# Preparation of an attention and feed-forward kernel: constant products between TensorE's stages, two banks for the first queries, and another order of VectorE's low parts, last maximum and rounding

### What does this kernel compute?

```
xn = _layernorm(x, axis=-1)
x = x + attention(xn, ...) + ffn(xn, w1, b1, w2, b2)

def attention(x, ...):                      # x is xn
    kv_c = x @ W_kv_down                    # 64 latents
    q_c  = x @ W_q_down                     # 192 ranks
    k = [kv_c @ W_k_nope, rope(kv_c @ W_k_rope)];  v = kv_c @ W_v
    q = [q_c @ W_q_nope,  rope(q_c @ W_q_rope)]
    attn = softmax(causal(q k^T * scale));  return (attn v) @ W_o

def _quant_per_tensor(x):
    scale = jnp.maximum(jnp.max(jnp.abs(x)) / QMAX, EPS)
    q = jnp.clip(jnp.round(x / scale), -QMAX, QMAX).astype(jnp.int8)
```

### What does the change do?

1. TensorE gets 38 more constant products, in six places: 4 ahead of `keys(0)`, 6 behind it, 10 ahead of `keys(1)`, 8 behind it, 4 behind `join_weights(1)` (all into bank 7), and 6 behind `join_weights(2)` (bank 5).
2. `BANK_OF[1]` and `BANK_OF[3]` are 4: the second chunk of each of the first two queries goes to bank 4, which `turn_weights` uses too, so `turn_weights(2)` and `(3)` wait for the query that was there, and the chunk waits for ScalarE's copy of the weights. ScalarE reads chunk 0 of entry 0 ahead of `keys_high(1)` and chunk 1 behind it.
3. TensorE does `turn_weights(2)` and `down(2)` ahead of `spread_rows`, which stood ahead of both.
4. VectorE does `xt_low(2)` and `xt_low(3)` ahead of the last part's maximum, `down_low(2)` ahead of reading the spread maximum, and all four `round_part` behind `down_low(3)`: part 0 ahead of `weight_low(2)`, parts 1 to 3 between it and `weight_low(3)`. One `largest` moves behind `weight_low(1)`.

```diff
 BANK_OF = [7 if i < ONE_BANK else 6 + i % 2 for i in range(MISC_END)] + [4, 5]
+BANK_OF[1] = BANK_OF[3] = 4
...
             keys_high(0)
             weight_high(1)
+            query(None, 0, 0, 0)
             keys_high(1)
-            both_chunks(0)
+            query(None, 0, 1, 1)
...
-            for t in range(NPART - 1):
-                largest(t)
+            largest(0)
+            largest(1)
             weight_low(1)
+            largest(2)
+            xt_low(2)
+            xt_low(3)
             largest(NPART - 1)
             dve.wait_ge(S["xpart_done"], NPART)
             dve.tensor_reduce(sm["xrow"], sm["xmax"], AX.X, ALU.max).then_inc(S["xmax_done"], 1)
-            xt_low(2)
-            xt_low(3)
+            down_low(2)
             dve.wait_ge(S["xmax_spread"], 1)
...
-            dve.wait_ge(S["xt_psum"], 2 * NPART)
-            round_part(0)
-            round_part(1)
...
-            down_low(2)
             down_low(3)
-            round_part(2)
+            dve.wait_ge(S["xt_psum"], 2 * NPART)
+            round_part(0)
             weight_low(2)
-            round_part(3)
+            for t in range(1, NPART):
+                round_part(t)
             weight_low(3)
...
                 if g:
                     pe.wait_ge(S["wqt_copied"], 2 * g)
+                if g >= 2:
+                    pe.wait_ge(S["misc4_used"], g - 1)
...
             join_weights(0)
+            keep_clock(bank[7], 4)
             pe.wait_ge(S["wkr_split"], 3)
             keys(0)
+            keep_clock(bank[7], 6)
             turn_weights(1)
+            keep_clock(bank[7], 10)
             keys(1)
+            keep_clock(bank[7], 8)
             join_weights(1)
+            keep_clock(bank[7], 4)
...
                 for k in range(2):
+                    if k:
+                        pe.wait_ge(S["wqt_copied"], 4 + 2 * m)
                     query(0, m, k, 2 * m + k, w_split[0][:, m, :, :])
...
             turn_xn(2)
             turn_xn(3)
+            turn_weights(2)
+            down(2)
             pe.wait_ge(S["xmax_done"], 1)
             spread_rows(bank[6], sm["xrow"]).then_inc(S["xmax_spread"], 1)
-            turn_weights(2)
-            down(2)
             down(3)
             first_queries(1)
             join_weights(2)
+            keep_clock(bank[5], 6)
             turn_weights(3)
             join_weights(3)
```

More of the change, by code:

```diff
@@ L664, in query @@
                    .then_inc(misc_used(idx), 1)
-            def both_chunks(m):
-                for k in range(2):
-                    query(None, m, 2 * m + k, k)
             def turned_integers(kind, k, idx):
@@ L700, in _ @@
             down(3)
-            both_chunks(1)
+            for k in range(2):
+                query(None, 1, 2 + k, k)
             weight_high(2)
@@ L1537, in _ @@
                     turn_pair(TURN_AT[i], MISC_END + TURN_AT[i], 2 * end)
-            pe.wait_ge(S["misc4_used"], 1)
-            pe.wait_ge(S["misc5_used"], 1)
+            pe.wait_ge(S["misc4_used"], BANK_OF.count(4))
+            pe.wait_ge(S["misc5_used"], BANK_OF.count(5))
             last_out(0)
```

### What does the profiler show before the change?

One profiled execution on the slowest core, in us unless ns is written; L12 is line 12 of the kernel. 1 busy time (PEld: TensorE's weight loads), 2 busy tenths in 40 slices (PEclk: granted clock), 3 DMA queues, 4 the chain that ended last, 5 costly groups with the idle time before them and its releaser, 6 DMA issues.

```text
span 632.0 us, 15802 instructions
## 1 busy us (share of the span) xinstructions
PE 569.6 (90%) x6298; PEld 413.9 (65%) x6298; DVE 528.4 (84%) x825; ACT 458.8 (73%) x713; POOL 459.5 (73%) x258
## 2 busy tenths in 40 slices
PE   7888986878989999999999989898999999988896
PEld 5556454556667666666677667676776767767475
DVE  5988678875897888888888889898888889898896
ACT  3546563887887677877788878787878888867962
POOL 3258866987688389948998878888888887770146
PEclk9879887999999899999999999999999999999999
DMA  8863795889899999999999999999999998999403
GB/s 244 268 205 94 224 179 120 135 149 180 163 189 191 173 167 173 169 175 187 162 173 161 162 161 174 189 171 187 154 180 142 173 153 163 158 158 162 90 1 134
DMA packets 323657, 104.15 MB, mean 165 GB/s; under 512 B 305856, under 2 KB 316672, under 8 KB 323456
## 3 DMA queue, kind: packets, MB, share of 16 engines
q1 hardware_dynamic: 320112, 97.82, 84.7%
q10 hardware_dynamic: 3472, 5.31, 3.1%
HBM read 19.21 MB, written 8.39 MB: 44 GB/s over the span
## 4 chain that ended last, share of the span: by engine, by line
PE 44%; DVE 20%; DMA 16%; ACT 7%; POOL 5%; issue 5%; SPq 2%; DVEq 0%; POOLq 0%; ACTq 0%
PE psum L1183 41%; DMA pt<-p_src 14%; DVE small L996 5%; DVE p_src L1004 3%; ACT psum L734 3%; DVE small L1119 3%; SPq L416 2%; ACT p_src L728 2%; POOL res L586 1%; PE psum L1400 1%; DVE bnst L832 1%; DVE acc L844 1%; POOL q_raw L530 1%; DMA acc<-in_L_attn_x 1%; POOL q_swap L524 1%
## 5 line engine op out<-in xcount | busy, mean ns | idle before, releaser
L728 ACT ACTIVATE p_src<-psum,small 128x1024 f16<-128x1024 f32 (+7 forms) x256 | 184.0, 744 | 114.1 <-DVE small L996 113.8
L996 DVE TENSOR_REDUCE small<-psum 128x1 f32<-128x1024 f32 (+7 forms) x256 | 186.6, 749 | 45.4 <-PE psum L1183 44.9
L1004 DVE TENSOR_TENSOR p_src<-psum,p_src 128x1024 f16<-128x1024 f32 (+2 forms) x192 | 182.5, 951 | 28.2 <-ACT psum L734 26.6
L734 ACT ACTIVATE psum<-psum,small 128x1024 f32<-128x1024 f32 (+7 forms) x256 | 179.0, 722 | 0.0
L1183 PE MATMUL psum<-kv_tok,pt 128*128 128x65 f16 (+1 forms) x3456 | 138.3, 193 | 22.5 <-DMA pt<-p_src 17.0
L1183 PEld LDWEIGHTS psum<-kv_tok,pt 128*128 128x128 f16 x3456 | 122.9, 98 | 49.3 <-issue 27.0
L1183 PE MATMUL psum<-k_hi,q_hi 128*128 128x512 f16 (+3 forms) x384 | 125.7, 331 | 13.3 <-POOL q_lo L539 5.1
L1183 PE MATMUL psum<-k_lo,q_hi 128*128 128x512 f16 (+3 forms) x384 | 126.5, 330 | 0.0
L1183 PE MATMUL psum<-k_hi,q_lo 128*128 128x512 f16 (+3 forms) x384 | 126.5, 330 | 0.0
L521 POOL TENSOR_TENSOR q_swap<-q_raw,sin_sb 32x1024 f32<-32x1024 f32 x32 | 75.2, 2350 | 55.4 <-ACT q_raw L663 54.7
L530 POOL TENSOR_TENSOR q_raw<-q_raw,q_swap 64x1024 f32<-64x1024 f32 x32 | 76.1, 2377 | 2.5
(11 more groups left out here) (173 smaller groups left out, 862.2 us busy)
## 6 DMA issues: line engine op xcount, KB each, us to landing
pt<-p_src SPq DMA_TRANSPOSE x288, 3.8
acc<-in_L_attn_x SPq DMA_DIRECT2D x8, 512.0 KB, 5.6
wq_split<-w_split SPq DMA_DIRECT2D x4, 1024.0 KB, 5.0
wq<-wq_split ACTq DMA_DIRECT2D x12, 256.0 KB, 3.1
ffn_t<-in_L_attn_W_o SPq DMA_DIRECT2D x1, 2048.0 KB, 19.6
k_rotated<-k_split SPq DMA_DIRECT2D x8, 256.0 KB, 2.6
w_sb<-in_L_ffn_w SPq DMA_DIRECT2D x2, 1024.0 KB, 7.5
out_x<-res SPq DMA_DIRECT2D x8, 256.0 KB, 2.2
```

What stands on the lines that cost most here:

```text
L728: ins = act.activation(p_src[u][:, 0, at:at + w], psum[:, COLS[i]:COLS[i] + w], ACT.Exp, bias=nb)
L734: ins = act.activation(ps, ps, ACT.Exp, bias=nb)
L996: dve.tensor_reduce(sm["mcol"][:, NT * (n % 2) + i:NT * (n % 2) + i + 1], psum[:, COLS[i]:COLS[i] + (i + 1) * P], AX.X, ALU.max, negate=True)\
L1004: dve.tensor_tensor(p_src[u][:, 1, :], psum[:, o:o + WIDE[u]], p_src[u][:, 0, :], ALU.subtract)\
```

### How long did it take before?

| | us |
|---|---|
| median of 3 executions | 638.79 |
| lowest and highest of them | 633.93, 644.43 |
| the profiled execution, whole | 633.81 |
| its span, first to last instruction | 632.0 |

### What was expected?

Bound: a dense pipeline with waits, its preparation hanging on TensorE from 34.52 us. TensorE's terms summed to -3.85; a loop start 3.2 to 5.4 earlier, taken as -4.0, gave 634.8 from the median 638.79; forecast 634.0, range 628 to 641.

### What happened to the run time?

Run time went down by 1.3%.

The changed kernel takes 630.22 us in the median of four executions (627.88 to 636.44), the kernel before 640.15 (633.93 to 644.43, four executions). The ratio is 0.9873 with a 95% interval of 0.9824 to 0.9923, so 5 to 11 us less. The time lies in the stated range, 3.8 us under the 634.0, the sign is right, but the step is larger than the 4.0 us of the sum: 8 us by this ratio, and 0.9839 (0.9791 to 0.9887) and 0.9867 (0.9773 to 0.9961) in two more comparisons. The profiled executions themselves differ by only 3.1 us (630.70 against 633.81). Why the medians differ by so much more than the profiles is the subject of the experiments.

A forecast was written before the change was run, and what follows sets the result against it.

The forecast's parts named there:

- Bank waits: TensorE's second query chunks: the waits for ScalarE to empty bank 7, 0.78 and 1.51 us, go once bank 4 is used.
- Spread and order: Moved `spread_rows` and VectorE's new order: cost 0; maximum joined at about 45.3, TensorE's spread at 46.6, 1.3 us of cover.
- Contended roundings: VectorE's three roundings between the last two `weight_low`, beside GpSimd's rotation: between 2.3 and 7.1 us.
- The first 28 constants: Constant products in TensorE's waits ahead of `join_weights(1)`: cost 0 while the clock is full, and gain 0 too.
- Join and queries at full clock: `join_weights(1)` 2.54 instead of 4.07 us, net -1.05; first two query chunks 1.27 instead of 3.28 us, -2.0 including a bank wait.
- The six products behind `join_weights(2)`: On TensorE ahead of `join_weights(3)`: +0.7 us, nothing hides them; a further -1.5 if the clock holds was taken as 0.
- the constants' clock term: Preparation on TensorE: full clock credited with 1.5 us at `join_weights(1)`, before added products, and 1.2 us in the queries.
- The rival with a clock that goes its own way: Falls and rises move in each execution, so only bank waits count: -1.1 us, 637.7; chance 0.13.
- a clock of 1.00 up to 40 us: Sign of being right: TensorE's granted clock is 1.00 from 26 to 40 us.
- a join of 2.5 us: Sign of being right: `join_weights(1)` on TensorE takes about 2.5 us from about 34.5.
- `join_weights(3)` at 57.5: Sign of being right: `join_weights(3)` on TensorE starts at about 57.5 us.
- a first maximum between 63 and 65: Sign of being right: the first score maximum on VectorE starts between 63 and 65 us, against 68.28 before.

### Why was the prediction right, and where its size was off?

Right in sign and range; the step of 4.0 us was about half of the real one. That the time lies within 3.8 us of the 634.0 is in part luck: the sum from the median gave 634.8, the forecast was set lower because a median of three may fall low, and with the median of before at 640.15 a step of 4.0 would have ended at 636. By its own steps:

- **Bank waits**, -0.78 and -1.51 us: both gone in the changed profile, and banks alone measured 0.9959, 2.6 us, with the wide interval given above. Sized right.
- **Spread and order**, 0: the forecast of 1.3 us of cover for `spread_rows` came out as 1.2, with both its sides some 3 us later than counted (maximum joined at 48.29 instead of 45.3, spread at 49.47 instead of 46.6), so this is luck in part. Order alone made no measurable difference. The low parts of the second batch stopped being late only in company with the banks (1.59 us of wait with banks alone).
- **Contended roundings**, up to 7.1 us: 3.19, beside GpSimd's short passes over `w_split` (1.18 us instead of the 0.72 that a pass alone took), and they ended before the second rotation at 63.29. VectorE did not become the bound.
- **The first 28 constants**, cost 0 and "their gain, too, is 0 here": cost right, in the profile they only shortened waits (1.77 to 0.31). The clock stayed full through the keys and transposes in all three profiles.
- **Join and queries at full clock**, -1.05 and the clock's share of -2.0: not held in full in any profile of the changed kernel. `join_weights(1)` took 3.49, 2.53 and 3.94 us, and all three had half clock under the queries. In the first profile the chunks cost 2.28 and 1.81 us, and the transposes of the second batch began at 43.08 against 43.14: TensorE had won nothing yet.
- **The six products behind `join_weights(2)`**, +0.7 and no gain: wrong. `join_weights(3)` took 2.53, 2.54 and 2.59 us in the three profiles of the changed kernel, 2.54 with the constants alone and 2.58 without the first 28. Without any constant products it took 4.07, 3.94 and 4.14 in the kernel before and 4.14 with banks and order, so 1.5 us that the sum had put at 0. (In the one profile with the 38 at a dense place, some 16 us ahead of it, it took 2.94, which stays unexplained.) The first scores stayed at full clock in the first profile alone. This error and the one before cancelled: TensorE started the scores at 62.64, 60.60 and 62.09, mean 61.8, where the sum had 61.55, and the first maxima lie 3.8 us under the 68.28 in the mean.
- **The failed step is the size of the constants' clock term.** In the sum they were worth 1.55 us: 1.05 at the join and about 1.2 in the queries, less 0.7 for the six. Measured alone they give 0.9884, 7.4 us (4.5 to 10.4), and on top of banks and order 5.7 by the medians. I had priced only those pieces of half clock that one trace showed, and took that trace as the typical one. It had a clock of 0.973 where 76 executions have 0.965, and two further profiles have more half clock in the preparation and their first maximum 5.0 and 1.7 us later. The rival with a clock that goes its own way was right in that the fall moves from execution to execution, and wrong in its conclusion: the constants gained. That a moving fall makes their protection worth more than one trace shows fits this, but it is argued: no run shows where the whole 5.7 to 7.4 us arise, as is said below.

Of the signs named ahead, a clock of 1.00 up to 40 us (it fell at 35 to 37), a join of 2.5 us (one profile of three) and `join_weights(3)` at 57.5 (60.18, 58.13, 59.57) did not come. The missing waits for `q_raw`, the spread without a wait and a first maximum between 63 and 65 (65.05, 63.35, 64.98; the first misses by 0.05) did.

The page "TensorE: Matmul & The Clock Gate" of the Trainium skill, section "Part 1: The HAM clock gate", says that the monitor runs free of the kernel and that slow products vary in number from run to run. The three profiles of the kernel before agree, with 41.0, about 50 and about 46 us as the end of the same spell.

The rule of the page "SBUF — State Buffer", section "SBUF: two separate sides", that a VectorE instruction in a mode with both ports and a GpSimd instruction shut each other out for a whole instruction, fits the changed profile too: three roundings took 3.19 us where 0.75 each is 2.25, and the GpSimd passes beside them were longer by about 0.45 us each. A case in which the block waits once per long GpSimd pass did not occur.

What stays open is where the whole time gains the constants' 5.7 us. The place of the saved half clock can be read. In the first 75 us and in the long rest, the profile without them (banks and order stay):

```profile
0.00:75.00 75.00, 67.02 (x333) 45.16 (x333) 55.38 (x126) 38.40 (x72) 44.20 (x45) 0.86 0.70 215
75.00:620.00 545.00, 496.41 (x5896) 363.42 (x5895) 461.67 (x691) 418.65 (x641) 405.77 (x208) 0.98 0.92 158
```

and the third profile of the changed kernel:

```profile
0.00:75.00 75.00, 68.86 (x375) 47.13 (x376) 55.52 (x126) 38.84 (x72) 43.80 (x45) 0.93 0.72 212
75.00:620.00 545.00, 498.89 (x5919) 365.66 (x5920) 466.67 (x695) 419.99 (x641) 410.91 (x211) 0.98 0.92 159
```

The kernel before has 0.86, 0.77 and 0.82 in the first stretch, the changed kernel 0.95, 0.95 and 0.93; behind 75 us all fourteen profiles have 0.98 or 0.99, with constants or without. So of the 23 us of half clock between mean clocks of 0.965 and 0.983 some 19 are found in the first 75 us (0.82 against 0.94 in the means of three), and none behind. By the line through the executions they would be worth some 7 to 8 us, yet these two profiles hardly show it: the first maximum differs by 0.7 us, the seventh `q_lo` pass of GpSimd starts at 174.7 and 174.8 us, and only then do they part, by 3.5 us until the thirty-first (549.6 and 546.1), with a clock of 1.00 in both from 175 to 545 us. Against the mean of the changed kernel's three profiles that without constants is 1.2 us later at the first maximum, 2.0 at the seventh pass, 3.3 at the thirty-first and 4.4 at the end. One profile without constants, with a clock above its own kernel's mean (0.969 against 0.965), can't tell what an early saving does later from the scatter of executions.

### What carries over to other kernels?

Where TensorE waits between narrow or half-height products, a few constant products inside the wait can keep its clock full at little cost: here 38 of them alone brought 4.5 to 10.4 us. Their worth must be read from the times and granted clocks of many executions, not from one trace. Before a sum is built on one profiled execution, compare its clock and time with those of the other executions; if it is at the edge, the sum inherits that, and the same holds for the profile of an experiment. Put the products where the profiles show the clock to fall: 38 in line at another place gained nothing, and at the low clock each took 0.20 us instead of 0.11.

### What did the runs show that I had not expected?

- Executions of one kernel on one chip differ by 13.5 us (632.99 to 646.51 among 23), and the granted clock goes along with about half of the variance (correlation -0.74 over 76).
- The half clock was saved in the preparation, but at about 175 us a profile with constants and one without were level; the difference in time appeared later, at full clock in both.
- 18 more products in the joins did not beat the changed kernel (631.15 against 630.62), though the clock of their profile was 1.00 through the whole preparation (20 to 66 us).
- 38 constant products in line at a dense place, 4.31 us of TensorE, cost at most 2.0 us of the whole time.
